# A routed expert's up projection by tokens instead of by features, for the blocks of 128 rows

### What is the reference?

```python
def _moe_forward(x, router_w, w1, w2, shared_gate_up, shared_down, shared_gate_w):
    logits = xf @ router_w
    probs = jax.nn.softmax(logits, axis=-1)
    topw, topi = jax.lax.top_k(probs, K)
    combine = zeros.at[arange(n)[:, None], topi].add(topw)
    h = jax.nn.silu(jnp.einsum('nd,edf->nef', xf, w1))   # up projection
    ye = jnp.einsum('nef,efd->ned', h, w2)               # down projection
    routed = jnp.einsum('ne,ned->nd', combine, ye)
    ...
```

### Which lines change?

In the blocks with one row tile of 128 rows the up projection now has tokens on the partitions: for each half (`hu` units), x is the stationary operand, and 8 k times 3 passes of 512 columns write 128x512 of PSUM. ScalarE applies silu straight from PSUM into `he_t`. TensorE transposes that in two units of four (`ht`), and ScalarE and VectorE split the transposes into he_hi and he_lo. The second `ht` unit lies behind two `xe` units of the next block, and all `xe` units now come before the down projection. The other blocks keep the old order and operations; their semaphore counts are adapted (left out here, with some unchanged lines).

```diff
@@ -158,18 +158,26 @@
         units += [("up", h * HK + n) for n in range(HK)]
     xe_units = lambda q: [("xe", q, s, f) for s in range(len(ROWS_OF[q])) for f in range(2)]
     y_units = lambda q: [("y", q, h, s) for h in range(2) for s in range(len(ROWS_OF[q]))]
-    he_units = lambda q: [("he", q, n) for n in range(KF // 2)]
+    ONE = [len(rows) == 1 for rows in ROWS_OF]
+    he_units = lambda q: [("hu", q, h) for h in range(2)] if ONE[q] else [("he", q, n) for n in range(KF // 2)]
+
+    def between(q, following):
+
+        if ONE[q]:
+            return [("ht", q, 0)] + following[:2] + [("ht", q, 1)] + following[2:] + y_units(q)
+        return following[:2] + y_units(q)[:1] + following[2:] + y_units(q)[1:]
+
     units += [("sd", 0, 0)] + xe_units(0)
     units += [("sd", 0, i) for i in range(1, NT)]
     for q in range(FIXED):
-        units += he_units(q) + xe_units(q + 1)[:2] + y_units(q)[:1] + xe_units(q + 1)[2:] + y_units(q)[1:]
+        units += he_units(q) + between(q, xe_units(q + 1))
     U0 = len(units)
...
@@ -279,6 +287,7 @@
         he_s = at("he_s", R2 + 4 * XE + 2 * HW * 4, [128, 2, 2, B], f32)
+        he_t = at("he_t", R2 + 4 * XE + 2 * HW * 4, [128, 2, HW], f32)
...
@@ -524,13 +533,18 @@
-            results += he_units(q) + xe_units(q + 1)
+            if ONE[q]:
+                results += [("ht", q, 0)] + xe_units(q + 1)[:2] + [("ht", q, 1)] + xe_units(q + 1)[2:]
+            else:
+                results += he_units(q) + xe_units(q + 1)
-        rows_in = [nth[xe_units(q)[-1]] for q in range(LOOP + 1)]
+        rows_in = [max([nth[xe_units(q)[-1]]] + ([nth[("ht", q - 1, 1)]] if q and ONE[q - 1] else [])) for q in range(LOOP + 1)]
+        sums = [sum(0 if one else KF // 2 for one in ONE[:q]) for q in range(LOOP + 1)]
+        silus = [sum(2 if one else KF // 2 for one in ONE[:q]) for q in range(LOOP + 1)]
...
@@ -1041,7 +1055,23 @@
                 rows_hi(key)
             split_hi(J_X)
 
-            def expert(q, j=None):
+            def hidden_tokens(q):
+
+                job, rows = J_X + 4 * q, ROWS_OF[q][0]
+                for h in range(2):
+                    key = ("hu", q, h)
+                    split_hi(job + h + 1)
+                    wait_unit(key)
+                    nc.scalar.activation(he_t[0:rows, h, :], PS(key)[0:rows, 0, :], ACT.Silu).then_inc(silu_done, 1)
+                    act.wait_ge(silu_done, silus[q] + h + 1)
+                    act.sem_inc(free[slot(key)], 1)
+
+            def hidden_across(q, h):
+
+                key, rows = ("ht", q, h), ROWS_OF[q][0]
+                hi_of(key, he_hi[:, h * HK:(h + 1) * HK, 0:rows], PB(key)[:, 0:HK * rows].rearrange("p (k t) -> p k t", t=rows))
+
+            def hidden_features(q, j=None):
 
                 job, width = J_X + 4 * q, sum(ROWS_OF[q])
                 for h in range(2):
@@ -1051,13 +1081,25 @@
                         in_s = he_s[:, n % 2, :, 0:width]
                         wait_unit(key, j)
                         copy(in_s, PS(key)[:, :, width:2 * width]).then_inc(he_copied, 1)
-                        act.wait_ge(he_added, by(q * (KF // 2) + n + 1, j, KF // 2))
+                        act.wait_ge(he_added, by(sums[q] + n + 1, j, KF // 2))
                         nc.scalar.activation(in_s, in_s, ACT.Silu).then_inc(silu_done, 1)
-                        act.wait_ge(silu_done, by(q * (KF // 2) + n + 1, j, KF // 2))
+                        act.wait_ge(silu_done, by(silus[q] + n + 1, j, KF // 2))
                         copy(he_hi[:, 2 * n:2 * n + 2, 0:width], in_s).then_inc(hi_out, 1)
+
+            def expert(q, j=None):
+
+                job, tiles = J_X + 4 * q, len(ROWS_OF[q])
+                if ONE[q]:
+                    hidden_tokens(q)
+                    hidden_across(q, 0)
+                else:
+                    hidden_features(q, j)
                 for key in xe_units(q + 1)[:2]:
                     rows_hi(key, j)
-                tiles = len(ROWS_OF[q])
+                if ONE[q]:
+                    hidden_across(q, 1)
+                    for key in xe_units(q + 1)[2:]:
+                        rows_hi(key)
                 for h in range(2):
                     split_hi(job + 2 + h + 1, j)
                     for s, rows in enumerate(ROWS_OF[q]):
@@ -1075,7 +1117,7 @@
                         else:
                             to = y_block(j, s, h * HW, (h + 1) * HW)
                         act.dma_start(to, y_s[0:rows, s, :]).then_inc(y_stored[s], 16)
-                        if h == s == 0:
+                        if h == s == 0 and not ONE[q]:
                             for later in xe_units(q + 1)[2:]:
                                 rows_hi(later, j)
 
@@ -1772,7 +1814,13 @@
             for i in range(1, NT):
                 shared_out(0, i)
 
-            def expert(q, j=None):
+            def hidden_across(q, h):
+
+                at_ = (slice(None), slice(h * HK, (h + 1) * HK), slice(0, ROWS_OF[q][0]))
+                key = ("ht", q, h)
+                lo_of(key, he_lo[at_], PB(key)[:, 0:HK * ROWS_OF[q][0]].rearrange("p (k t) -> p k t", k=HK), he_hi[at_])
+
+            def hidden_features(q, j=None):
 
                 job, width = J_X + 4 * q, sum(ROWS_OF[q])
                 for h in range(2):
@@ -1781,16 +1829,31 @@
                         key = ("he", q, n)
                         in_s = he_s[:, n % 2, :, 0:width]
                         two = lambda t: t[:, 2 * n:2 * n + 2, 0:width]
-                        dve.wait_ge(he_copied, by(q * (KF // 2) + n + 1, j, KF // 2))
+                        dve.wait_ge(he_copied, by(sums[q] + n + 1, j, KF // 2))
                         V_.tensor_tensor(in_s, PS(key)[:, :, 0:width], in_s, ALU.add).then_inc(he_added, 1)
                         V_.drain().then_inc(free[slot(key)], 1)
                         dve.wait_ge(hi_out, by(nth[key], j, BR))
                         V_.tensor_tensor(two(he_lo), in_s, as32(two(he_hi)), ALU.subtract).then_inc(lo_out, 1)
+
+            def expert(q, j=None):
+
+                job = J_X + 4 * q
+                if ONE[q]:
+                    split_lo(job + 1)
+                    split_lo(job + 2)
+                    hidden_across(q, 0)
+                else:
+                    hidden_features(q, j)
                 for key in xe_units(q + 1)[:2]:
                     rows_lo(key, j)
-                split_lo(job + 3, j)
+                if ONE[q]:
+                    hidden_across(q, 1)
+                else:
+                    split_lo(job + 3, j)
                 for key in xe_units(q + 1)[2:]:
                     rows_lo(key, j)
+                if ONE[q]:
+                    split_lo(job + 3)
                 split_lo(job + 4, j)
 
             for q in range(FIXED):
@@ -2270,10 +2333,24 @@
             for i in range(1, NT):
                 shared_out(0, i, J_D)
 
-            def expert(q, j=None):
+            def hidden_tokens(q):
+
+                job, rows = J_X + 4 * q, ROWS_OF[q][0]
+                for h in range(2):
+                    key = ("hu", q, h)
+                    claim(key)
+                    by_tokens(key, PS(key)[0:rows, 0, :], (xe_hi, xe_lo), job + h, slice(0, rows),
+                              comes=lambda k: weights_in(job + h, k)).then_inc(ready[slot(key)], 1)
+
+            def hidden_across(q, h):
+
+                rows = ROWS_OF[q][0]
+                pe.wait_ge(silu_done, silus[q] + h + 1)
+                transposes(("ht", q, h), lambda a: he_t[0:rows, h, a * 128:(a + 1) * 128], HK, rows, rows)
+
+            def hidden_features(q, j=None):
 
                 job, width = J_X + 4 * q, sum(ROWS_OF[q])
-                pe.wait_ge(lo_out, by(rows_in[q], j, BR))
                 for h in range(2):
                     wh, wl = w_hi[(job + h) % 2], w_lo[(job + h) % 2]
                     for n in range(h * HK // 2, (h + 1) * HK // 2):
@@ -2289,18 +2366,36 @@
                                            stop=k == KF - 1)
                         last.then_inc(ready[slot(key)], 1)
 
+            def arrivals(q, j):
+
+                if ONE[q]:
+                    return lambda k: nth[("ht", q, k // HK)] if k % HK == 0 else None
+                return lambda k: by(nth[("he", q, k // 2)], j, BR) if k % 2 == 0 and k >= KF // 2 else None
+
+            def expert(q, j=None):
+
+                job = J_X + 4 * q
+                pe.wait_ge(lo_out, by(rows_in[q], j, BR))
+                if ONE[q]:
+                    hidden_tokens(q)
+                    hidden_across(q, 0)
+                else:
+                    hidden_features(q, j)
                 pe.wait_ge(xg_loaded, by(gathered[q + 1], j, 16 * BC))
                 for key in xe_units(q + 1)[:2]:
                     rows_across(key, j)
+                if ONE[q]:
+                    hidden_across(q, 1)
+                    for key in xe_units(q + 1)[2:]:
+                        rows_across(key)
                 for h in range(2):
```

(9 more changed lines are left out.)

### What did one profiled run look like?

One profiled execution on the slowest core, in us unless ns is written; L12 is line 12 of the kernel. 1 busy time (PEld: TensorE's weight loads), 2 busy tenths in 40 slices (PEclk: granted clock), 3 DMA queues, 4 the chain that ended last, 5 costly groups with the idle time before them and its releaser, 6 DMA issues.

```text
span 1063.5 us, 16078 instructions
## 1 busy us (share of the span) xinstructions
PE 1047.4 (98%) x6128; PEld 904.0 (85%) x6128; DVE 635.0 (60%) x962; ACT 472.6 (44%) x771; POOL 78.5 (7%) x123
## 2 busy tenths in 40 slices
PE   7999999999999999999999999999999999999998
PEld 5889998887788999978888999989789887877877
DVE  6789967766565765432366352345487486557546
ACT  4413354538787413220232422224577476556540
POOL 5000010000000000000000054000100010000004
PEclk9999999999999999999999999999999999999999
DMA  9722112123312122541200634243767878677617
GB/s 354 297 80 80 41 41 80 40 79 128 119 51 71 49 79 80 186 129 39 79 1 4 220 114 112 80 178 118 263 239 279 286 275 299 234 264 245 235 41 294
DMA packets 76694, 156.44 MB, mean 147 GB/s; under 512 B 8489, under 2 KB 8987, under 8 KB 76618
## 3 DMA queue, kind: packets, MB, share of 16 engines
q1 hardware_dynamic: 65656, 127.30, 34.6%
q0 software_dynamic: 6416, 20.00, 5.3%
q10 hardware_dynamic: 4546, 8.10, 2.1%
HBM read 133.89 MB, written 21.49 MB: 146 GB/s over the span
## 4 chain that ended last, share of the span: by engine, by line
PE 82%; DVE 7%; ACT 4%; DVEq 2%; DMA 2%; issue 1%; POOL 1%; POOLq 0%; ACTq 0%; SPq 0%
PE ps L1855 21%; PE ps L1856 21%; PE ps L1857 21%; PE ps L2287 7%; DVE w_lo L1106 3%; PE ps L2288 3%; PE ps L1954 1%; PE ps L2186 1%; PE ps L2187 1%; PE ps L2117 1%; PE ps L2118 1%; PE ps L1968 1%; PE ps L1901 1%; ACT src_oh L885 1%; DMA y_second<-expert_rows,slots 1%
## 5 line engine op out<-in xcount | busy, mean ns | idle before, releaser
L2287 PE MATMUL ps<-xe,w_hi 128*128 128x304 f32 (+3 forms) x512 | 137.4, 350 | 1.6 <-DVE w_lo L1106 1.6
L2288 PE MATMUL ps<-xe,w_lo 128*128 128x152 f32 (+3 forms) x512 | 123.1, 240 | 0.0
L1112 DVE TENSOR_TENSOR w_lo<-w_raw,w_hi 128x2048 fp32r<-128x2048 f32 x41 | 93.1, 2289 | 38.5 <-ACT w_hi L771 36.3
L2287 PEld LDWEIGHTS ps<-xe,w_hi 128*128 128x128 f32 x512 | 96.1, 188 | 4.8 <-DVE w_lo L1106 2.7
L1855 PE MATMUL ps<-w_hi,xt_hi 128*128 128x512 f32 (+1 forms) x240 | 96.0, 400 | 3.6 <-DVEq L1422 2.0
L2288 PEld LDWEIGHTS ps<-xe,w_lo 128*128 128x128 f32 x512 | 97.7, 191 | 0.3
L1106 DVE TENSOR_TENSOR w_lo<-w_raw,w_hi 128x1024 fp32r<-128x1024 f32 x68 | 78.8, 1221 | 31.7 <-ACT w_hi L767 31.3
L771 ACT CAST w_hi<-w_raw 128x2048 fp32r<-128x2048 f32 x41 | 77.2, 1909 | 45.1 <-PE ps L2187 36.2
L1106 DVE TENSOR_TENSOR w_lo<-w_late,w_hi 128x1024 fp32r<-128x1024 f32 x64 | 74.1, 1220 | 36.3 <-ACT w_hi L767 34.9
L1857 PE MATMUL ps<-w_hi,xt_lo 128*128 128x512 f32 (+1 forms) x240 | 93.6, 390 | 0.0
L1856 PE MATMUL ps<-w_lo,xt_hi 128*128 128x512 f32 (+1 forms) x240 | 93.6, 390 | 0.0
(11 more groups left out here) (354 smaller groups left out, 2212.7 us busy)
## 6 DMA issues: line engine op xcount, KB each, us to landing
w_raw<-in_L_ffn_w SPq DMA_DIRECT2D x64, 512.0 KB, 5.5
w_late<-in_L_ffn_w SPq DMA_DIRECT2D x64, 512.0 KB, 3.8
w_raw<-in_L_gnn_W_neigh SPq DMA_DIRECT2D x8, 1024.0 KB, 6.7
w_raw<-in_L_gnn_W_self SPq DMA_DIRECT2D x8, 1024.0 KB, 5.0
w_raw<-in_L_ffn_shared_gate_up SPq DMA_DIRECT2D x8, 1024.0 KB, 6.1
expert_rows<-ctx_s POOLq DMA_DIRECT2D x15, 512.0 KB, 13.3
w_raw<-in_L_mix_Wv SPq DMA_DIRECT2D x4, 1024.0 KB, 13.2
w_raw<-in_L_mix_Wk SPq DMA_DIRECT2D x4, 1024.0 KB, 5.0
```

Of the source, the lines that this page charges most:

```text
L1112: V_.tensor_tensor(w_lo[b][:, k, :], w_raw[s][:, :, :], as32(w_hi[b][:, k, :]), ALU.subtract).then_inc(lo_done, 1)
L2287: mat(PS(key)[:, a, 0:2 * width], wh[:, k, w_cols], xe[:, :, k, 0:width], start=k == 0, stop=False)
L2288: last = mat(PS(key)[:, a, 0:width], wl[:, k, w_cols], xe_hi[:, k, 0:width], start=False, stop=k == KF - 1)
```

### What were the times without the change?

| | before |
|---|---|
| median of 3 runs | 1065.79 us |
| lowest, highest | 1065.7, 1067.96 us |
| profiled execution: its time / its span | 1065.63 / 1063.5 us |
| TensorE (PE) busy | 1047.4 us, 98% of the span |
| VectorE (DVE) busy | 635.0 us, 60% |
| ScalarE (ACT) busy | 472.6 us, 44% |
| granted TensorE clock, mean | 1.0 |
| DMA, mean | 147 GB/s |

### What was predicted before the run?

TensorE was taken to bound the two 128-row blocks. The terms 2.4 - 1.1 + 0.8 gave 2.1 us a block, 4.2 us for both, so 1061.6 us, range 1059.0 to 1064.2 us.

### What happened to the run time?

The edit hardly moved the run time (-0.26%).

| | before | after |
|---|---|---|
| median, same series of runs | 1065.88 us (18 runs) | 1063.47 us (18 runs) |
| lowest, highest | 1065.49, 1067.96 us | 1062.05, 1064.96 us |
| profiled execution: its time / its span | 1065.63 / 1063.5 us | 1064.5 / 1062.5 us |
| TensorE busy | 1047.4 us | 1043.1 us |
| granted TensorE clock, mean | 1.0 | 0.997 |

The ratio is 0.9974, 95% interval 0.9967 to 0.9981: faster by 2.4 us. The forecast was 1061.6 us; the direction held, the gain was a little over half of the 4.2 us expected.

A forecast was written before the change was run, and what follows sets the result against it.

The forecast's parts named there:

- The sum: Over both 128-row blocks: 2.1 us saved in each, 4.2 us in all.
- TensorE's work and the ring: Per 128-row block: TensorE's work falls 2.4 us; the four-slot PSUM ring delays the down projection about 1.1 us.
- The next block's wait for split weights: At the next block's first weights, TensorE's wait of 0.8 us should go.
- The reason given: For the 0.8 us wait going: the down projection starts later, behind its splits.
- The second block behaves as the first: The second 128-row block saves the same 2.1 us as the first, 4.2 us for both.
- The rival named: At the second silu, behind four weight casts: late weights or splits cost 3.3 us a block, near 1068.2 us; slower 0.07.

The follow-up runs named there:

- 5 in the second: The kernel after, unchanged, run once more beside the kernel before: 1063.73 us beside 1065.93 us, ratio 0.9980.

### Why the direction was right and the gain too large

**The main cause.** The new up projection gives each of the two 128-row blocks about 3 us, so some 6 us are there to be had. The kernel took 1063.47 us instead of 1065.88 us, a gain of only 2.4 us, because most of what the second block gives is lost again: in every profile to a wait for a store, and in about half of the executions also to half clock. With the change made in the first block alone the gain was already 3.0 us; with the change in both, the store wait removed by a second buffer and TensorE's idle gap filled with repeated transposes, it was 5.2 us (1060.74 beside 1065.93 us). A further part is lost behind the last matmul, and its cause is open (see below).

**The sum at full clock came out by luck.** The prediction expected 2.1 us from each block, 4.2 us in all. In the profile without half clock the stretch from the first row transposes to the last (701 to 1004 us) took 302.8 us instead of 306.9 us, 4.1 us less; but that is 3.1 us from the first block and 2.8 from the second, less 1.8 us lost in the block behind. A term that was too small and one that was missing cancelled.

**TensorE's work and the ring: right.** The prediction gave a block 2.4 us less matmul and transpose work and 1.1 us of new waits for PSUM slots, net 1.3 us. The block went from 27.9 to 26.4 us, 1.5 us, and the waits in its gap are 0.8 + 0.3 us. One small reading was missing: the kernel before had a wait of 0.3 us of its own ahead of the down projection (783.8 us), beside the wait for split weights. The 48 matmuls took 11.2 us for 14.6 us. Moving two of the six short units behind the first down-projection unit left one wait of 0.4 us of the three, and that kernel took 1059.82 us beside 1066.36 us.

**The next block's wait for split weights: it went as expected, but was sized too small.** It was put at the 0.8 us that the profile lists as idle. It cost twice that: from the start of the next block to its transposes the kernel before needed 20.8 us (795.7 to 816.5) and the kernel after 19.2 us (794.4 to 813.6). Matmuls are recorded longer than the distance between them (0.37 us against 0.20 us to the next start), so part of a wait hides under the record of the matmul ahead. Seven starts of the wide matmul in 3.3 us, where 16 fit into 4.5 us, show it; the idle column does not. With this term a block gives 3.1 us and not 2.1 us. The reason given, a later start of the down projection, is not what the traces show: it starts at 783.2 us, before the change at 783.8 us. What moved is VectorE: with all row transposes ahead of the down projection it starts the next block's weight splits at 791.3 us instead of 794.3 us.

**The second block behaves as the first: the step that failed.** The prediction expected the same 2.1 us from both blocks and had no term for the store of the result. ScalarE's copy of the second half of the result waits for the store of the first half out of the same buffer. That store took 6.4 to 7.0 us while the DMA engines were almost always busy, against 2.1 to 3.7 us for the last store near the end of the kernel (96 rows instead of 128), where they are nearly idle. The weight casts stand behind the copy, VectorE's splits behind the casts, and behind the splits the additions that free the PSUM slots; so TensorE waited 0.8 us for a slot in one profile and 1.5 us in another, and the block behind took 40.8 and 41.5 us instead of 39.7 us. With a second store buffer it took 39.8 us.

The wait itself is not special to the second block: behind the first the copy waited 2.4 us for its store, and nothing was lost there: TensorE waited for nothing from 794 to 836 us, and with the change in the first block alone the next stretch took 68.5 us, as in the kernel before (68.4 us). The likely difference is what follows. Behind the first block comes one of 208 rows, and TensorE needs 9.6 us for half of its up projection (32 pairs at 0.30 us); VectorE began the splits for the other half 5.3 us before TensorE came to them (798.7 and 804.0 us). Behind the second block comes one of 152 rows, 8.0 us a half (32 pairs at 0.25 us), and the splits began only 4.0 us ahead (868.6 and 872.6 us). These margins are worked out from rows, and no run changed the width of the following block, so this reason is argued and not shown.

The Trainium skill says in "DMA: Bandwidth & Descriptors", section "Issuing engines are not separate DMA queues", that DMAs started by the scalar, sync or gpsimd engine run on the same 16 DMA engines and interleave. The trace agrees: ScalarE's queue issues the store and SyncE's the weights, and the 256 KB store takes 6.4 us with the DMA share at 0.95 to 1.10.

**The clock was not in the sum at all.** Behind the gap of the second block, where TensorE was busy for 0.42 and 0.59 us of two successive microseconds, the granted clock fell to 1.2 GHz for about 3.4 us (852.1 to 855.5 us) and matmuls followed each other after 0.43 us instead of 0.23 us. The block went from 65.6 us without the fall to 67.1 us with it. It is not in every execution. Only profiled executions show it directly; for the others I go by the mean clock, which was 0.997 in the two profiles with the fall and 0.999 or 1.0 in those without. 14 of 29 executions had a mean clock of 0.998 or 0.997, and so had 2 of 5 with the second store buffer. None had it of the 10 executions of the two kernels whose gap was filled with repeated transposes, of the 8 with the change in the first block alone and of the 5 with four short units instead of six; in these 23 the mean clock was 0.999 or 1.0. That ties the fall to the gap in the second block, though the gap alone does not decide it: a profile of the same kernel has the same gap and no fall. The first block's gap is nearly as long (1.1 us against 1.2 us, with transposes of 80 rows in it instead of 24) and never showed a fall in a profile; why is not settled. The Trainium skill describes in "TensorE: Matmul & The Clock Gate", section "A second HAM failure mode: psum-queue depth-cycling", a bf16 kernel in which TensorE's short idle times between groups of matmuls, as it cycles through PSUM banks, make the clock oscillate. The trace agrees in part: three waits of 0.4 us for PSUM slots stand right before the fall, but it is one fall and no oscillation.

**The two losses are not added.** When the clock falls, TensorE is late, and what it waits because of the store shrinks from 1.5 to 0.8 us. Both profiles end up near each other: 107.9 us over the second block and the one behind with the fall, 107.1 us without, 108.1 us before the change. So of what is lost in these two blocks the store wait is the larger part: at full clock it alone takes 1.8 us of the second block's 2.8 us.

**The rival named.** The prediction's strongest case against itself held that weight casts ahead of the second silu would let the whole chain come late and end at 1068.2 us. That did not happen: the first transposes followed the up projection at once (779.2 us), those behind the second silu started without a wait (780.5 us), and the waits in the gap were for PSUM slots. Its thought of ScalarE's casts coming late was true one stage on, behind a store.

**What stays open.** From the last block's row transposes on, the profile of the kernel before needs 48.0 us from the last of them to the end, the two profiles of the kernel after 50.1 and 49.4 us, and those of the five varied kernels 48.4 to 50.8 us. That is 1.4 to 2.1 us of the missing gain, as much as the store wait takes. TensorE has no part in it: up to the last copy of results it is 17.0 or 17.1 us in all eight profiles. What differs is the last store, 2.08 us before and 2.1 to 3.7 us after, and above all the last gather, 8.32 us before and 8.9 to 10.5 us in the seven others. Whether the change makes these transfers longer, or the one profile of before was short, was not tested.

The same stretch may answer a second question. Filling the gap alone brought 4.4 us (1061.99 beside 1066.36 us), but the executions of the unfilled kernel without a fall gained only 2.9 us (10 in the first series) and 2.3 us (5 in the second), though between the milestones the two kernels' profiles are alike. So half clock accounts for only a part of what filling the gap gave.

### What carries over to other kernels?

Read what a wait costs from milestone to milestone, with rows that exist in both kernels, and not from the idle column alone: here pipelined matmul records hid half of a wait of 1.6 us. When a stage gets shorter, ask of each buffer next to it, the store's too, how long its transfer takes at that moment, who stands in line behind the engine that waits for it, and how much time the next block leaves: the same wait was free ahead of 208 rows and cost up to 1.8 us ahead of 152. And when short units follow each other through a ring, spread them among the long ones: the idle gap costs its own length and may cost the clock as well.

### What was not expected of the hardware?

- Half clock came after a gap of about 1.2 us made of three waits of 0.4 us, within 4 us of transposes, and, by the mean clock, only in about half of the executions of the same program.
- Filling the gap with 12 repeated transposes kept the clock at its upper level in all 10 executions and cost no time at all (111.8 us with and without them).
- A store of 256 KB took 6.4 to 7.0 us while weights streamed in, one of 192 KB 2.1 to 3.7 us with the DMA engines nearly idle.
